# Two recurrences and a mixture of experts on one core: input products over eight steps instead of six, and another order of claims in VectorE's plan

**Profile.** The page is one execution under the profiler, slowest core; times in us unless marked ns, Lnnn a source line. Parts: engine busy times, 40 slices in busy tenths (PEclk is TensorE's granted clock), DMA queues, the critical chain, the costliest instruction groups (busy, mean ns, idle before and its releaser), DMA issues.

```text
span 1199.2 us, 57413 instructions
## 1 busy us (share of the span) xinstructions
PE 1086.1 (91%) x24190; PEld 995.4 (83%) x24190; DVE 966.4 (81%) x5050; ACT 603.2 (50%) x2836; POOL 0.2 (0%) x4
## 2 busy tenths in 40 slices
PE   6888988898898889888459999999999999999996
PEld 6777877787787778777359999999999999999996
DVE  6688888888888888887878888887888887877778
ACT  3444444444444444443336666566656665656574
POOL 0000000000000000000000000000000000000000
PEclk7555555555555555555559999999999999999999
DMA  6010111011011101100000000000000000000002
GB/s 208 16 30 16 30 30 30 16 30 29 16 30 29 30 16 29 30 16 12 23 2 3 4 3 3 3 3 3 3 3 4 3 3 3 3 3 3 3 3 71
DMA packets 10450, 23.88 MB, mean 20 GB/s; under 512 B 1992, under 2 KB 4688, under 8 KB 10192
## 3 DMA queue, kind: packets, MB, share of 16 engines
q1 hardware_dynamic: 9760, 20.14, 5.8%
q10 hardware_dynamic: 432, 0.08, 0.0%
HBM read 18.12 MB, written 2.10 MB: 17 GB/s over the span
## 4 chain that ended last, share of the span: by engine, by line
PE 78%; DVE 13%; ACT 5%; issue 3%; DMA 0%; ACTq 0%; DVEq 0%
PE bank L322 27%; PE bank L512 15%; PE bank L521 14%; PE bank L300 9%; PE bank L482 6%; PE bank L476 6%; DVE hs L811 4%; ACT pre L657 4%; ACT gr L646 1%; DVE rh_hi L928 1%; DVE X L1231 1%; DVE X L1003 1%; PE bank L394 1%; DVE stage L1063 1%; ACT tcell L700 1%
## 5 line engine op out<-in xcount | busy, mean ns | idle before, releaser
L322 PE MATMUL bank<-hs,early 128*128 128x8 f16 x4080 | 186.4, 169 | 54.3 <-DVE hs L811 51.6
L521 PE MATMUL bank<-Sh,early 128*128 128x256 f16 x1136 | 230.4, 273 | 4.9 <-DVE early L1090 4.9
L512 PE MATMUL bank<-early,Sh 128*128 128x128 f16 x2272 | 233.2, 220 | 0.5 <-DVE early L1033 0.5
L322 PEld LDWEIGHTS bank<-hs,early 128*128 128x128 f16 x4080 | 148.6, 105 | 94.4 <-DVE hs L811 89.4
L512 PE MATMUL bank<-early,Sl 128*128 128x128 f16 x1136 | 204.4, 220 | 0.0
L512 PEld LDWEIGHTS bank<-early,Sh 128*128 128x128 f16 x2272 | 182.9, 98 | 1.0 <-DVE early L1033 0.6
L723 ACT ACTIVATE early<-bank,eb1s 128x128 f32<-128x128 f32 x568 | 171.1, 357 | 17.7 <-PE bank L512 12.1
L476 PE MATMUL bank<-h_parts,Sl 128*128 128x8 f16 x3072 | 151.1, 167 | 20.6 <-DVE h_parts L1069 19.3
L476 PEld LDWEIGHTS bank<-h_parts,Sl 128*128 128x128 f16 x3072 | 125.5, 97 | 37.9 <-DVE h_parts L1069 31.6
L521 PE MATMUL bank<-Sl,early 128*128 128x256 f16 x568 | 154.8, 273 | 0.0
L695 ACT ACTIVATE stage<-fg_sum 128x64 f32<-128x64 f32 x256 | 74.3, 290 | 153.1 <-DVE fg_sum L1053 152.1
(11 more groups left out here) (147 smaller groups left out, 2271.5 us busy)
## 6 DMA issues: line engine op xcount, KB each, us to landing
stage<-in_split SPq DMA_DIRECT2D x32, 384.0 KB, 3.2
out<-rows_last SPq DMA_DIRECT2D x16, 128.0 KB, 2.4
X<-in_xT SPq DMA_DIRECT2D x3, 512.0 KB, 12.7
pre<-in_c SPq DMA_DIRECT2D x1, 768.0 KB, 4.5
pre<-in_w SPq DMA_DIRECT2D x1, 768.0 KB, 6.7
pre<-in_u SPq DMA_DIRECT2D x1, 768.0 KB, 7.9
early<-in_eb SPq DMA_DIRECT2D x1, 640.0 KB, 3.8
X<-in_xT SPq DMA_DIRECT2D x1, 384.0 KB, 10.5
```

Source lines behind the costliest of these rows:

```text
L322: last = nc.tensor.matmul(psum[:, m, :], w[:, gate, k, m * P:(m + 1) * P], a[:, k * B:(k + 1) * B], start=False, stop=False, skip_group_ch ...
L512: last = nc.tensor.matmul(out_, w[:, m, cols], x[:, h, k, :], start=k == 0 and n == 0, stop=k == K - 1 and n == 2)
L521: last = nc.tensor.matmul(acc, part[:, t % 3, j, :], w[:, m, f * D:(f + 1) * D], start=f == 0 and n == 0, stop=False, skip_group_check=True)
```

**Timings so far.**

| | us |
|---|---|
| median of three runs (1201.46 to 1203.43) | 1201.52 |
| profiled execution, its own time | 1200.94 |
| its span | 1199.2 |
| TensorE busy | 1086.1 (91%) |
| VectorE busy | 966.4 (81%) |
| ScalarE busy | 603.2 (50%) |

**Reference program.**

```python
x = x + gru(x, cond)          # layer 0: recurrence over 256 steps, state 256 wide
x = x + gated_scan(x, cond)   # layer 1: cumulative sums over the steps
x = x + recurrence2(x, cond)  # layer 2, below
x = x + experts(x, cond)      # layer 3: top 2 of 4 networks by a gate, and a shared one

def recurrence2(x, Wk, Wr, c0, h0):
    x_proj = einsum('bli,ig->blg', x, Wk)
    def step(carry, xp_t):
        c, h = carry
        f, o, g = split(xp_t + h @ Wr, 3, axis=-1)
        c_new = c * sigmoid(f) + (1 - sigmoid(f)) * tanh(g)
        h_new = sigmoid(o) * tanh(c_new)
        return (c_new, h_new), h_new
    ...
```

**Change tried.** The six groups of six products are laid out as one list of 36. A step gets an equal share of the list (four or five matmuls) in all eight steps of a chunk; in the first chunk it is seven steps, from step one on. In the plan, networks' rows now claim their steps before the sums of tiles do. Sums over a whole tile are still two operations, one for each half of the features; sums over a part of a tile become one operation for both halves.

```diff
-        def project(out_, wh, wl, m, parts, start):
+        PRODUCTS = [(k, n) for k in range(K) for n in range(3)]
+
+        def project(out_, wh, wl, m, parts, start, products=PRODUCTS):
             cols = slice(m * P, (m + 1) * P)
-            for k in range(K):
-                for n, (w, h) in enumerate(((wh, 0), (wl, 0), (wh, 1))):
-                    last = nc.tensor.matmul(out_, w[:, k, cols], parts[:, h, k, :].rearrange("p (t b) -> p t b", b=B),
-                                            start=start and k == 0 and n == 0, stop=False, skip_group_check=True)
+            for k, n in products:
+                w, h = ((wh, 0), (wl, 0), (wh, 1))[n]
+                last = nc.tensor.matmul(out_, w[:, k, cols], parts[:, h, k, :].rearrange("p (t b) -> p t b", b=B),
+                                        start=start and k == 0 and n == 0, stop=False, skip_group_check=True)
             return last
...
             free = {t for t in range(T) if t % CH not in (0, 1, 6)}
-            rows, sums = {}, {}
-            for n, (i, a, z) in enumerate(SUMS):
-                for k in range(K) if i < N_TILES - 1 else ():
-                    place = next(s for s in range((i + 1) * TS + 2, T) if s in free)
-                    free.discard(place)
-                    sums[place] = (n, k)
+            rows, sums, shared = {}, {}, {}
             for t in range(FIRST_UP, LAST_UP + 4):
                 for q, m in finished_at(t):
                     place = next((s for s in range(t, min(t + 3, T)) if s in free), t)
                     free.discard(place)
                     rows.setdefault(place, []).append((q, m, t))
+                    if m == 0:
+                        shared[NETS[q][0]] = place
+            for n, (i, a, z) in enumerate(SUMS):
+                whole = z - a == TS
+                for k in range(K if whole else 1) if i < N_TILES - 1 else ():
+                    place = next(s for s in range((i + 1) * TS + 2, T) if s in free)
+                    assert place < shared[i]
+                    free.discard(place)
+                    sums[place] = (n, slice(k, k + 1) if whole else slice(0, K))
             return rows, sums
...
-            def project2(c, n):
-
-                g, m = divmod(n, K)
-                banks, at = (FG, n) if g < 2 else (O, m)
-                project(banks[c % 2][:, :, at, 0, :], gate_at(Sh, WK[g]), gate_at(Sl, WK[g]), m, x_parts[:, c % 2],
-                        start=at == 0)
+            def project2(c, a, z):
+
+                for n in range(3 * K):
+                    products = [p for i, p in enumerate(PRODUCTS) if a <= n * len(PRODUCTS) + i < z]
+                    if products:
+                        g, m = divmod(n, K)
+                        banks, at = (FG, n) if g < 2 else (O, m)
+                        project(banks[c % 2][:, :, at, 0, :], gate_at(Sh, WK[g]), gate_at(Sl, WK[g]), m, x_parts[:, c % 2],
+                                start=at == 0, products=products)
+
+            ALL2 = 3 * K * len(PRODUCTS)
...
-                if 1 <= u <= 3 * K and t - u + CH < T:
-                    if u == 1:
+
+                steps, n = (CH - 1, u - 1) if t < CH else (CH, u)
+                if n >= 0 and t - u + CH < T:
+                    if n == 0:
                         pe.wait_ge(x2_parts, t - u + 2 * CH)
-                    project2(c + 1, u - 1)
+                    project2(c + 1, n * ALL2 // steps, (n + 1) * ALL2 // steps)
...
                 if t in SUMS_AT:
-                    n, k = SUMS_AT[t]
-                    tile_sum(n, slice(k, k + 1)).then_inc(part_ready, 1)
+                    n, ks = SUMS_AT[t]
+                    tile_sum(n, ks).then_inc(part_ready, len(range(K)[ks]))
```

More of the change, by code:

```diff
@@ L495, in step2 @@
                 high_weights(step_o, 2).then_inc(o_psum, 1)
-                if 1 <= u <= 3 * K and t - u + CH < T:
-                    if u == 1:
+                steps, n = (CH - 1, u - 1) if t < CH else (CH, u)
+                if n >= 0 and t - u + CH < T:
+                    if n == 0:
                         pe.wait_ge(x2_parts, t - u + 2 * CH)
-                    project2(c + 1, u - 1)
+                    project2(c + 1, n * ALL2 // steps, (n + 1) * ALL2 // steps)
             pe.wait_ge(stage_free, N_PIECES)
             pe.wait_ge(x2_parts, CH)
-            for n in range(3 * K):
-                project2(0, n)
+            project2(0, 0, ALL2)
             def up(t, j, m, f, x):
```

**Estimate beforehand.** The prediction took each step of the second recurrence to last the longer of TensorE's queue and the loop back to h_parts. A gain of 0.35 us in 18 chunks, 6.3 us, led to 1195.2 us, between 1192.0 and 1199.0.

**Effect.** The kernel needs nearly the same time, 0.33% less.

| | before | after |
|---|---|---|
| median of six runs each, us | 1202.47 | 1198.36 |
| ratio of the runs, 95% interval | | 0.9967 (0.9956 to 0.9979) |
| profiled execution: its own time, us | 1200.94 | 1199.44 |
| span, us | 1199.2 | 1197.7 |

The account below looks back on a forecast made before the run.

Parts of the forecast that it names:

- the tiles with four networks hold the gain: Second recurrence, nine tiles (18 chunks): TensorE's queue loses to the loop twice a chunk; with five networks the queue wins.
- the row in step zero delays the scan, and that the plan takes this away: VectorE, step zero: a row behind the add of states, ahead of the scan; moved, the loop falls from 2.24 to about 2.0 us.
- the gain is 0.35 us in each of 18 chunks: Four-network chunks of the second recurrence: from 16.77 to 16.4 us each, 6.3 us in all.
- step seven took 1.93 us before: Second recurrence, one chunk boundary read from the chain: step seven, without input products, lasts 1.93 us.
- the even step would take TensorE's 2.05 us: Each of eight steps in a four-network chunk: 1.91 us without products plus 0.14 of products, 2.05.
- the waits of the weight loads, 9.7 us, are the ceiling: TensorE's waits for h_parts, 640 to 1150 us: 37 waits, 9.7 us in all, the ceiling of the gain.
- no step gets slower by the rows and sums in steps two to five: Steps two to five: rows and sums crowd there, with a queue 0.05 us shorter; a slowdown was not the expected case.
- The rival that the time rises to 1205: Steps two to five: if the loop takes 2.2 us, a chunk loses about 0.2 net; time 1205; chance of slower 0.05.

**Why the forecast gain was right in its sign and too large in its size.**

The main cause: before, every second chunk of the tiles with four networks had a finished row of a network in step zero on VectorE, between the add of the states and the cell's scan. It lengthened the loop of that step (from the gate sums through VectorE and ScalarE to the next state, and back through TensorE) from 2.09 to 2.30 us, nine times in all. With VectorE's new plan alone, which takes the row out of that step, the kernel took 1199.63 us against 1201.66 before, and 1.95 us of the recurrence were gone. The rest is the even spread of the input products: with the spread alone the kernel took 1199.79, and 1.60 us of the recurrence were gone, for steps of six input products (2.10 to 2.16 us) now have at most five and fall to the loop's 2.09, or to 2.13 where the shared network's input is added as well. Together that is 3.63 us in the recurrence, and 4.1 in the medians (3.3 against the later runs of the kernel before), where 6.3 had been forecast.

- **That the tiles with four networks hold the gain: right.** They gave 3.23 of the 3.63 us; the tiles with five networks, in which TensorE's queue sets the step, gave nearly all of the other 0.40.
- **That the row in step zero delays the scan, and that the plan takes this away: right, but its loop was put too low.** With the row moved and the products left where they were, the step fell to 2.09, not to 2.0.
- **That the gain is 0.35 us in each of 18 chunks, from about 16.77 us a chunk to 16.4: the term that failed, on both of its sides.** After the change a chunk of the tiles with four networks takes 16.79 us (33.57 for two), not 16.4, since the loop holds each step at 2.09 or more; that took 0.39 from the gain. Before, a chunk took 16.97 in the mean (33.93 for two), not 16.77, since steps zero and seven were read too short and some steps took 2.16; that gave 0.20 back. What is left is 0.18 a chunk, 3.23 us in all. That the two errors partly cancelled is luck: with 2.09 in place of 2.05 in the forecast's own sum, 0.05 a chunk or 0.9 us would have been left. The sum also took one chunk boundary for all 18, and that was one with a row; the row stands in step zero once in two chunks.
- **That step seven took 1.93 us before: wrong reading.** The prediction took the starts of pieces in the chain of waits for the starts of steps. A piece begins where the piece ahead of it ended, and the ends of matmuls are modelled: the piece of 689.55 begins after the weight loads had already waited and started, at 689.50. From one start of h_parts to the next, step seven took 2.10 (687.16 to 689.26). What the pieces make too short here they make too long behind it: the next one to begin a step, from 691.79 to 694.11, lasts 2.32, and the three together 6.49, as much as three steps by the starts of h_parts (687.16 to 693.65).

```profile
689.50 0.32 PEld L476 LDWEIGHTS bank<-h_parts,Sl 128*128 128x128 f16 x10 [0.23 <-DVE h_parts L1069]
```

- **That the even step would take TensorE's 2.05 us: wrong.** The loop takes 2.09, whatever TensorE has to do below that. With 34 of a chunk's 36 input products left out it was 2.09 still.
- **That the waits of the weight loads, 9.7 us, are the ceiling: not exceeded, but far from what they cost.** With VectorE's new plan alone 36 waits and 7.7 us were left, in steps of 2.09 us that no fuller queue makes shorter.
- **That no step gets slower by the rows and sums in steps two to five: right.** A step with a row of 0.41 us there takes 2.10 after (694.71 to 696.81), as without it: no add of the states stands ahead of it, and the scan starts 0.59 us after the gate sums (695.64 to 696.23). The rival that the time rises to 1205 did not come about.

The loop can be read off one step of the kernel after (step 49, with only those lines that follow each other in it; PEld is a weight load, L1087 the low part of the state, L1065 the gate sums, L707 and L712 the two tanh, L1075 the scan):

```profile
692.91 0.18 DVE L1087 TENSOR_TENSOR h_parts<-stage,h_parts 128x16 f16<-128x16 f32 x1
...
693.14 0.27 PEld L493 LDWEIGHTS bank<-h_parts,Sh 128*128 128x128 f16 x8
...
693.54 0.23 DVE L1065 TENSOR_REDUCE fg_sum<-bank 128x32 f32<-128x64 f32 x1
...
693.80 0.29 ACT L707 ACTIVATE stage<-fg_sum 128x64 f32<-128x64 f32 x1 [0.38 <-DVE fg_sum L1065]
...
694.12 0.29 DVE L1075 TENSOR_TENSOR_SCAN stage<-stage 128x64 f32<-128x64 f32 x1
...
694.45 0.23 ACT L712 ACTIVATE tcell<-stage 128x16 f32<-128x16 f32 x1 [0.28 <-DVE stage L1075]
...
694.71 0.18 DVE L1081 SCALAR_TENSOR_TENSOR h_parts<-gz,tcell 128x16 f16<-128x16 f32 x1
```

Each begins 0.03 to 0.05 us after the one ahead of it ends, apart from the stretch from the weight loads to the gate sums (0.40 us from start to start). From the low part of the state to the next h_parts it is 1.80 us, and the low part follows h_parts by 0.29: 2.09 in all. The loop goes through the low part, not through h_parts alone: the loads of L493 begin 0.05 us after the low part ends. Before, behind a step of six products, it was 0.06 (687.63 to 687.69), so TensorE was hardly late there either, which fits the 0.01 us that the spread won in such a step. The chain counts this stretch under PE, so it shows TensorE alone at work while the loop sets the pace.

**What to carry to other kernels.**

Where a recurrence runs beside filler work, a step costs the longer of the loop and the queue, so measure both before work is moved: the loop from the starts of one instruction that it carries round, in a step that has slack. Levelling a queue pays only down to the loop (here from 2.10 to 2.09 in most steps, and by 0.03 to 0.06 in a few); spare work that stands in the loop costs its whole overhang (0.2 us), so look first for the steps in which two pieces of spare work meet, and count how often they do.

**What the runs showed of the hardware that was not expected.**

Busy TensorE did not tell the loop from the queue. Over 625 to 1150 us the kernel after shows (busy us of PE, PEld, DVE, ACT, POOL, then the granted clock)

```profile
625.00:1150.00 525.00, 524.49 (x11446) 498.64 (x11445) 426.18 (x2085) 319.43 (x1525) 0.00 (x0) 1.00 0.01 3
```

and the kernel with 34 of 36 products left out

```profile
625.00:1150.00 525.00, 524.17 (x10630) 478.94 (x10631) 434.32 (x2120) 325.18 (x1553) 0.00 (x0) 1.00 0.01 3
```

Busy matmul time is the same, 524 of 525 us; only the weight loads fall, from 498.6 to 478.9. The Trainium skill, Perfetto Trace Analysis, "Identifying the Most-Contended Engine", says that for TensorE the headroom is to be judged by MFU or by the busy share of the weight loads; these two rows agree.

The granted clock of the first 586 us was 0.51 in the profiled execution before (about the 1.2 GHz level) and 1.00 after (2.4 GHz). Yet the second recurrence's first state came at 587.7 us with the lower clock and at 589.5 with the higher, and the first recurrence's main group of matmuls took 169 ns in the mean in both. With the new plan alone the record was 0.52 and with the spread alone 1.00, and the first state came at 588.1 and 588.2. The cause of the difference in the record stays open; it plays no part in the result, as the second recurrence ran at 1.00 from 640 us on before and after, and its first 16 steps, ahead of that, took 35.1 us in both.
